# Post-norm stack of eight layers on one core: norm scaling moved from VectorE to ScalarE in three stages, one transfer stage dropped, several loads reordered

### Which function is being tuned?

```python
x = _layernorm(x + L0_attn(x))   # softmax attention, 16 heads of 8
x = _layernorm(x + L0_ffn(x))    # 8 experts, each token goes to 2 (top_k softmax weights)
x = _layernorm(x + L1_attn(x))   # one head; softmax over the queries (axis=1), scale 1/128
x = _layernorm(x + L1_ffn(x))    # sigmoid(xr @ Wr.T) * (relu(xk @ Wk.T)**2 @ Wv.T), token shift
x = _layernorm(x + L2_attn(x))   # causal softmax attention, 16 heads
x = _layernorm(x + L2_ffn(x))    # as L1_ffn
x = _layernorm(x + L3_attn(x))   # linear attention, phi = elu + 1, causal running sums
x = _layernorm(x + L3_ffn(x))    # 16 experts, top-1, capacity 320 of 4096 tokens
```

### Which lines change?

- Norm in combine, single and linear: ScalarE applies it (`norm_scale`: an activation with a scale and a bias per token). GpSimd also computes that bias, -mean times rstd, in two more small operations.
- Between the first experts and the single stage, ScalarE writes the normed sequence directly into `xs`, where TensorE transposes it; the DMA from `xg` to `xs` goes away there. Combine and single are interleaved with a lag of 5 steps and no longer 6.
- In single, ScalarE's norm stands behind the bias of k and q in the step; in the combined step, the norm of combine comes behind all of single's.
- In linear, ScalarE's norm stands behind the step's exponentials.
- List: the DMAs that clear the tails of the experts' rows are issued half by SyncE and half by ScalarE; the weights of the first three groups are loaded before the wait for the scattered rows.
- Start: the large load of x on ScalarE's queue comes behind the small weight loads.
- Heads with routing: in the last steps GpSimd does `norm_rstd` ahead of the scatters.

```diff
         def transpose_x(pe, q, done):
-            pe.wait_ge(x_loaded[q.slot], 16 * (done // SLOTS + q.turn + 1))
+            loads = done if done < SEQS else done - SEQS
+            if done == SEQS:
+                pe.wait_ge(mixed.ln_x, 2 * (q.n + 1))
+            else:
+                pe.wait_ge(x_loaded[q.slot], 16 * (loads // SLOTS + q.turn + 1))
...
-        def norm_rstd(pool, q, done, of=None):
+        def norm_rstd(pool, q, done, of=None, shift=False):
...
+            if shift:
+                nc.gpsimd.tensor_scalar(of.ve[q.slot][:, :, 1:2], of.mv[q.slot][:, :, 0:1], -1.0, None,
+                                        ALU.mult).then_inc(of.ln_ve, 1)
+            pool.wait_ge(of.ln_ve, 3 * (done + q.n) + (2 if shift else 3))
+            scale = nc.gpsimd.tensor_tensor(of.rstd[q.slot][:, :, :], of.ve[q.slot][:, :, 0:1],
+                                            half[:, :].unsqueeze(2), ALU.pow)
+            if not shift:
+                scale.then_inc(of.ln_rs, 1)
+                return
+            scale.then_inc(of.ln_ve, 1)
+            pool.wait_ge(of.ln_ve, 3 * (done + q.n) + 3)
+            nc.gpsimd.tensor_tensor(of.shift[q.slot][:, :, :], of.ve[q.slot][:, :, 1:2], of.rstd[q.slot][:, :, :],
+                                    ALU.mult).then_inc(of.ln_rs, 1)
+
+        def norm_scale(act, q, done, of=None, bank=None, rows=None):
+            of = of or every
+            act.wait_ge(of.ln_rs, done + q.n + 1)
+            for t in range(2):
+                row = of.res[q.slot][:, t:t + 1, :] if bank is None else bank[:, t * P:t * P + P].unsqueeze(1)
+                to = rows[:, t:t + 1, 0:D] if rows is not None else xg[:, bass.ds(2 * q.n + t, 1), :]
+                nc.scalar.activation(to, row, ACT.Identity, bias=of.shift[q.slot][:, t, :],
+                                     scale=of.rstd[q.slot][:, t, :]).then_inc(of.ln_x, 1)
...
@@ heads_pool
             def step(at):
+                draining = at(0) is None
+                if draining and (q := at(5)):
+                    norm_rstd(pool, q, n)
...
-                if (q := at(5)):
+                if not draining and (q := at(5)):
                     norm_rstd(pool, q, n)
...
@@ single_scalar
                         nc.scalar.activation(kq[q.slot % 2][:, i, :], p1[:, i * S:i * S + S], ACT.Identity,
                                              bias=col(b)).then_inc(kq_sb, 1)
-            sweep(act, 6, step)
+                if (q := at(4)):
+                    norm_scale(act, q, n, bank=(po0, po1)[q.slot % 2])
+            return step
...
@@ single_vector
-                if (q := at(4)):
-                    norm_apply(dve, q, n, bank=(po0, po1)[q.slot % 2])
                 if (q := at(3)):
                     norm_stats(dve, q, n, bank=(po0, po1)[q.slot % 2])
...
@@ linear_scalar
                     nc.scalar.activation(el[s][:, :], low[s][:, :], ACT.Exp, scale=-1.0).then_inc(el_sb, 1)
+                if (q := at(3)):
+                    wait(act, xrt_ps, a + q.back(3))
+                    wait(act, rows_moved[q.slot], 32 * (SEQS // SLOTS) + 16 * q.turn)
+                    wait(act, scattered[q.slot], 64 * (SEQS // SLOTS) + 32 * q.turn)
+                    norm_scale(act, q, n, rows=rows3[q.slot])
...
@@ linear_vector
-                if (q := at(3)):
-                    wait(dve, xrt_ps, a + q.back(3))
-                    wait(dve, rows_moved[q.slot], 32 * (SEQS // SLOTS) + 16 * q.turn)
-                    wait(dve, scattered[q.slot], 64 * (SEQS // SLOTS) + 32 * q.turn)
-                    norm_apply(dve, q, n, rows=rows3[q.slot])
                 routing(None, 7)
                 if (q := at(2)):
                     dve.wait_ge(y3_ps, q.n + 1)
+                    wait(dve, ln_x, 2 * (n + q.back(3)))
...
-        def list_sync(sp):
-
-            sp.wait_ge(list_sb, 1)
-            for e in range(E0):
+        def list_tails(eng, of):
+
+            eng.wait_ge(list_sb, 1)
+            for e in of:
...
@@ experts_sync
             if first:
                 sp.wait_ge(list_sb, LIST)
+                for i in range(EARLY):
+                    load_weights(i, sp.value_load(g_exp[0:1, i:i + 1], min_val=0, max_val=E0 - 1))
...
+        AFTER = 5
+
+        def combine_scalar(act, a, then=None):
+            def step(at):
+                if then:
+                    then(behind(at, AFTER))
+                if (q := at(4)):
+                    if then:
+                        wait(act, xt_ps, SEQS + q.back(3))
+                    norm_scale(act, q, a, mixed, rows=xs[q.slot] if then else None)
+            sweep(act, 6 + AFTER if then else 5, step)
+
...
@@ combine_vector
                 if then:
-                    then(behind(at, 6))
-                if (q := at(4)):
-                    norm_apply(dve, q, a, mixed)
+                    then(behind(at, AFTER))
...
@@ scalar
             act.dma_start(row1[:, :], rows).then_inc(w_in, 16)
-            act.dma_start(xg[:, 2 * FIRST:, :], x[2 * FIRST:].rearrange("t p d -> p t d")).then_inc(x_in, 16)
             act.dma_start(rw0[:, :], router0).then_inc(w_in, 16)
...
                 act.dma_start(wo[t * LD:t * LD + LD, :], wo_l3).then_inc(w_in, 16)
+            act.dma_start(xg[:, 2 * FIRST:, :], x[2 * FIRST:].rearrange("t p d -> p t d")).then_inc(x_in, 16)
             heads_scalar(act, 0, 0, False, True)
+            act.wait_ge(consts, CONSTS)
+            list_tails(act, range(E0 // 2, E0))
             mixing_weights(act)
             experts_scalar(act, 0, S, NG, True)
-            single_scalar(act, N, N)
+            combine_scalar(act, 0, then=single_scalar(act, N, N))
...
-            linear_scalar(act, 5 * N, N)
+            linear_scalar(act, 5 * N, 5 * N, N)
             experts_scalar(act, NG, CAP3, E3, False)
+            combine_scalar(act, N)
```

More of the change, by code:

```diff
@@ L95, in __init__ @@
         self.mv, self.ln_mv = slots("mv", [P, 2, 2]), sem("ln_mv" + name)
-        self.ve, self.ln_ve = slots("ve", [P, 2, 1]), sem("ln_ve" + name)
+        self.ve, self.ln_ve = slots("ve", [P, 2, 2]), sem("ln_ve" + name)
         self.rstd, self.ln_rs = slots("rstd", [P, 2, 1]), sem("ln_rs" + name)
+        self.shift = slots("shift", [P, 2, 1])
         self.ln_x = sem("ln_x" + name)
@@ L289, in load_x @@
         def load_x(sp, q, done, normed):
-            if normed == "mixed":
-                wait_apart(sp, mixed.ln_x, 2 * (q.n + 1), passed)
-            else:
[L295 to L301, removed]
+            if normed:
+                wait_apart(sp, ln_x, 2 * (normed - SEQS + q.n + 1), passed)
+            else:
+                sp.wait_ge(x_first, 16)
+                if not (isinstance(q.n, int) and q.n < FIRST):
+                    sp.wait_ge(x_in, 16)
             wait_apart(sp, xt_ps, done + q.back(3), passed)
@@ L335, in norm_apply @@
-        def norm_apply(dve, q, done, of=None, bank=None, rows=None):
+            nc.gpsimd.tensor_scalar(of.ve[q.slot][:, :, 0:1], of.mv[q.slot][:, :, 1:2], EPS, None,
+                                    ALU.add).then_inc(of.ln_ve, 1 if shift else 3)
+            if shift:
+                nc.gpsimd.tensor_scalar(of.ve[q.slot][:, :, 1:2], of.mv[q.slot][:, :, 0:1], -1.0, None,
+                                        ALU.mult).then_inc(of.ln_ve, 1)
+            pool.wait_ge(of.ln_ve, 3 * (done + q.n) + (2 if shift else 3))
@@ L336, in norm_apply @@
+        def norm_apply(dve, q, done, of=None):
             of = of or every
@@ L338, in norm_apply @@
             for t in range(2):
-                row = of.res[q.slot][:, t:t + 1, :] if bank is None else bank[:, t * P:t * P + P].unsqueeze(1)
-                to = rows[:, t:t + 1, 0:D] if rows is not None else xg[:, bass.ds(2 * q.n + t, 1), :]
-                nc.vector.tensor_scalar(to, row,
+                nc.vector.tensor_scalar(xg[:, bass.ds(2 * q.n + t, 1), :], of.res[q.slot][:, t:t + 1, :],
                                         of.mv[q.slot][:, t, 0:1], of.rstd[q.slot][:, t, :],
@@ L1082, in linear_tensor, with linear_scalar @@
             sweep(pe, 8, step)
-        def linear_scalar(act, g, a):
+        def linear_scalar(act, g, n, a):
             def step(far):
@@ L1192, in step @@
                 if (q := at(3)):
-                    norm_rstd(pool, q, n)
+                    norm_rstd(pool, q, n, shift=True)
             sweep(pool, 9, step)
@@ L1433, in list_vector @@
             assert done[0] == LIST
-        def list_sync(sp):
-            sp.wait_ge(list_sb, 1)
-            for e in range(E0):
-                c = sp.value_load(count_i[0:1, e:e + 1], min_val=0, max_val=CAP0)
-                sp.dma_start(xs0[bass.ds(c + e * ROOM0, S), :].rearrange("(p r) d -> p (r d)", p=P),
-                             zt[:, 0:2 * RW]).then_inc(tails, 16)
+        def list_tails(eng, of):
+            eng.wait_ge(list_sb, 1)
+            for e in of:
+                c = eng.value_load(count_i[0:1, e:e + 1], min_val=0, max_val=CAP0)
```

(31 more changed lines are left out.)

### What did one profiled run look like?

One profiled execution on the slowest core, in us unless ns is written; L12 is line 12 of the kernel. 1 busy time (PEld: TensorE's weight loads), 2 busy tenths in 40 slices (PEclk: granted clock), 3 DMA queues, 4 the chain that ended last, 5 costly groups with the idle time before them and its releaser, 6 DMA issues.

```text
span 1385.7 us, 33056 instructions
## 1 busy us (share of the span) xinstructions
PE 1085.7 (78%) x9594; PEld 737.6 (53%) x9623; DVE 842.1 (61%) x3277; ACT 643.3 (46%) x1505; POOL 374.5 (27%) x602
## 2 busy tenths in 40 slices
PE   3998999886399994777778989998877889729940
PEld 1334444433288883676645555555566678616720
DVE  2788999994323334985645766767445577742237
ACT  2486777764244441554325655665633433204410
POOL 4001333334344444332200000000012133333553
PEclk9999999998599997999968999999999755559975
DMA  4322333311566777210032221221010011034523
GB/s 142 81 70 75 91 88 89 82 33 47 165 189 205 205 204 244 85 42 31 29 84 60 61 61 45 62 62 36 18 35 32 23 41 42 32 110 119 163 64 91
DMA packets 146573, 119.22 MB, mean 86 GB/s; under 512 B 16657, under 2 KB 134674, under 8 KB 146322
## 3 DMA queue, kind: packets, MB, share of 16 engines
q1 hardware_dynamic: 137488, 101.27, 25.7%
q0 software_dynamic: 7168, 14.37, 3.1%
q10 hardware_dynamic: 1794, 2.02, 0.5%
HBM read 47.26 MB, written 23.41 MB: 51 GB/s over the span
## 4 chain that ended last, share of the span: by engine, by line
PE 51%; DVE 20%; issue 11%; POOL 6%; DMA 4%; ACT 4%; SPq 2%; ACTq 1%; DVEq 1%; POOLq 0%; another core or an unknown queue 0%
PE po L1531 7%; PE po L475 5%; PE pm L438 5%; PE pt L1525 4%; PE pm L1525 4%; DVE xg L341 3%; POOL rstd L332 3%; PE pm L425 3%; PE p L394 3%; DVE mx L656 3%; DVE st L320 2%; DVE mv L323 1%; PE p L537 1%; PE p L572 1%; PE p L515 1%
## 5 line engine op out<-in xcount | busy, mean ns | idle before, releaser
L656 DVE TENSOR_REDUCE mx<-pm 128x2 f32<-128x512 f32 (+1 forms) x512 | 304.5, 618 | 117.4 <-PE pm L451 73.8
L600 ACT ACTIVATE ex<-pt 128x512 f32<-128x512 f32 (+1 forms) x512 | 268.8, 547 | 164.7 <-PE pt L444 87.1
L329 POOL TENSOR_SCALAR ve<-mv 128x2 f32<-128x2 f32 x96 | 22.3, 232 | 645.8 <-DVE mv L323 645.7
L438 PE MATMUL pm<-ks,qs 64*128 64x256 bf16 (+1 forms) x1024 | 173.0, 260 | 8.8 <-DVE mx L656 5.2
L444 PE MATMUL pt<-qs,ks 64*128 64x256 bf16 (+1 forms) x1024 | 164.9, 251 | 0.6 <-ACT ex L600 0.3
L1605 POOL DMA_INDIRECT result<-ye,to_row x128 | 122.5, 957 | 152.7 <-issue 108.1
L475 PE MATMUL po<-ex,va 128*32 128x256 f32 (+1 forms) x2048 | 153.2, 371 | 6.0 <-issue 6.0
L438 PEld LDWEIGHTS pm<-ks,qs 64*128 64x128 bf16 x1024 | 74.2, 98 | 88.7 <-issue 52.2
L1531 PE MATMUL po<-he,we 128*128 128x256 f32 (+1 forms) x448 | 112.9, 395 | 0.6 <-DVE yt L1569 0.4
L425 PE MATMUL pm<-hide_q,half_id 64*128 64x256 bf16 (+1 forms) x512 | 88.6, 259 | 16.2 <-DVE mx L656 9.5
L1531 PEld LDWEIGHTS po<-he,we 128*128 128x128 f32 x448 | 85.1, 190 | 19.2 <-DVE yt L1569 0.6
(11 more groups left out here) (294 smaller groups left out, 2468.2 us busy)
## 6 DMA issues: line engine op xcount, KB each, us to landing
we<-in_pack SPq DMA_DIRECT2D x40, 514.5 KB, 3.6
xs<-xg SPq DMA_DIRECT2D x96, 128.0 KB, 2.0
qs<-parts SPq DMA_DIRECT2D x192, 64.0 KB, 2.0
ks<-parts SPq DMA_DIRECT2D x192, 64.0 KB, 2.0
we<-in_pack SPq DMA_DIRECT2D x16, 512.0 KB, 3.6
xe<-sorted SPq DMA_DIRECT2D x56, 132.0 KB, 2.2
yr<-result SPq DMA_DIRECT2D x48, 128.0 KB, 2.2
xr<-xg SPq DMA_DIRECT2D x32, 128.0 KB, 2.3
```

What stands on the lines that cost most here:

```text
L438: last_m = pe.matmul(mine[:, e * S + k0:e * S + k1], queries, keys[:, k0:k1], start=not causal, stop=e == 1 or not causal)
L600: nc.scalar.activation(ex[j % 2][:, :, :].rearrange("p (e g) k -> p g e k", g=2)[:, 1 - u, :, lo:S], pt[:, u, :].rearrange("p (b k) -> p b ...
L656: nc.vector.tensor_reduce(mx[q.slot % 2][:, qt, u, 2 * b:2 * b + 2], pm[:, u, :].rearrange("p (b k) -> p b k", k=S)[:, :, 0:hi], AX.X, ALU ...
```

### What were the times without the change?

| | before |
|---|---|
| time, median of 3 runs | 1383.71 us (1382.24 to 1388.69) |
| profiled execution, its own time | 1387.51 us |
| its span | 1385.7 us |
| busy in the span: TensorE / VectorE / ScalarE / GpSimd | 1085.7 / 842.1 / 643.3 / 374.5 us |
| mean granted TensorE clock | 0.884 of full |

### Did it help?

Change in run time: +0.72%.

| | before | changed |
|---|---|---|
| time, median of 11 runs | 1389.06 us | 1397.03 us |
| ratio to before, 95% interval | 1 | 1.0072 (1.0051 to 1.0094) |
| span of the profiled execution | 1385.7 us | 1398.7 us |

The account below looks back on a forecast made before the run. In most stages touched, a chain of waits through several engines, VectorE among them, was taken to set the step. Terms 6 - 9 - 7 - 5 - 2.7 = -18 us gave 1366 us, range 1346 to 1384; faster 0.78, same 0.15, slower 0.07.

Parts of the forecast that it names:

- its balance for the one-head stage: Single: +12 us for the later norm, about 6 us given back at the stage's start, net +6 us.
- Single, the later norm: Single: ScalarE's norm starts 1.0 us later behind the bias of k and q; some 12 of 16 steps pay, +12 us.
- Single, the clock: Single: longer loop idles TensorE, its clock falls, +25 us, kernel 1391 us; not summed; slower overall given 0.07.
- Single, the start: Start of single: dropping the transfer into the slots and one step of lag gives back about 6 us.
- Linear: Linear: the norm leaves VectorE, said to carry the step; 0.60 us for some 15 steps, -9 us.
- Last combine: Last combine: sixteen norms leave busy VectorE, -9 us; GpSimd nears 1.5 us a sequence, so -7 us taken.
- Start: Kernel start: VectorE's idle 7.72 us for a small weight load shrinks until constants and the large weight load bind, -5 us.
- list: End of the list: first expert's weights, loaded early, no longer delay its matmuls after its input is ready, -2.7 us.
- the earlier rstd in the routing: Routing drain: the earlier rstd gains nothing, as GpSimd's scatters bound it, 0 us.

### Why was the prediction wrong?

The main cause: the norm of the one-head stage (single) was put behind the exponentials and the bias of k and q in ScalarE's order. TensorE's next output matmuls wait for that norm, and what stands ahead of it needs TensorE's scores of the same step; so the loop through both engines became longer, TensorE stood idle longer, and its clock fell. The stretch with this stage went from 158.4 to 182.7 us. With the same norm on the same engine moved ahead of the exponentials the stretch took 156.6 us and the kernel 1368.5 us, 0.983 of the kernel before; with the norm back on VectorE, 157.8 us and 1373.0 us. By these two times all else in the change together is worth some -16 to -20 us; their traces, taken on the longest execution of each, show -9 and -6. That 1368.5 us lie near the forecast of 1366 is luck, as the terms below differ from those forecast.

The step of the prediction that failed is its balance for the one-head stage: +12 us for the later norm and -6 at the stage's start, net +6, with the fall of the clock left out of the sum. The stage measured +24.3. Two further terms were mis-sized, linear by 6 us and the last combine by 8 us. Point by point, from the traces:

- *Single, the later norm, forecast +12 us.* Right in mechanism and near in size. Steps went from about 5.25 to 6.15 us where the clock was full; eleven of them are 9.9 us.
- *Single, the clock, named as the way to the other side (+25 us, kernel 1391 us) and not summed.* It came, at a third of that size. Five of those eleven steps took 7.8 and not 6.15 us, the granted clock was 0.89 where it had been 1.00, and four matmuls took 1.22 us in the slow steps and 0.71 in the others: 5 times 1.65 is 8 us more. TensorE's wait ahead of these matmuls had gone from 1.33 to 2.15 us in a step. The Trainium skill says (TensorE: Matmul & The Clock Gate, section "What's actually happening") that the throttled clock is the default and activity releases it; the trace agrees as far as it goes: with the norm first and TensorE waiting 0.26 us at most, the clock was 1.00 all through the steady part.
- *Single, the start, forecast -6 us for the dropped transfer and the lag.* It did not come: from the first load of combine to the first norm of single took 33.1 us before and 33.8 after. The transfer is gone (the first transpose of the stage comes 8.0 us after that load, where it came 10.2 after it), but from that transpose to the first norm took 22.9 us before and 25.8 after. With the norm put ahead of the exponentials, or back on VectorE, the way from the load to the first norm still took 31.8 and 32.9 us, so the longer steps are not the reason; what takes the gain back stays open.
- *Not in the forecast: ScalarE's drain.* From single's last norm to the next heads took 55.2 us before and 59.6 after, since ScalarE does the last norms before it may begin mixing; with the norm on VectorE again it took 54.0, with the norm on ScalarE ahead of the exponentials 58.9.
- *Linear, forecast -9 us, 0.6 us in each step that VectorE was said to carry.* This mechanism failed: seven steps in the middle took 62.0 us before and 61.6 after, so VectorE's norm did not set them. TensorE was busy 56.4 us of them in both, at a granted clock of 0.58; that it sets the step is likely but no run tests it. The trace shows -2.6 in all. The last two norms come 5.3 us sooner, and the first four 1.9 us later, a part that varies by 8 us between kernels with the same code of linear. With the norm back on VectorE the kernel took 1.0145 and 1.0142 of before, with and without the bias on GpSimd, against 1.0072, which is 10 us more: 5.3 to 6.4 us for the last two norms, and a stop of VectorE of 3.7 us that the changed kernel does not have at that place. So the move itself is worth some 5 to 6 us, an estimate from these rows, and at the end of the stage only.
- *Last combine, forecast -7 us.* It lost 1.1. VectorE's new wait for a slot asks, in the first copy of the rolled loop, for the norm of the sequence just before and not of four back: `q.back(3)` gives back only as much as the loop's first pass allows, and the loop began at sequence 0. Two stops of 2.46 us each. With more steps unrolled ahead of the loop the stage took 40.2 us, so -3.8 without the stops; the rest of the forecast was too much, as GpSimd with its two added operations needs 1.68 us a sequence and not 1.5.
- *Start -5 and list -2.7, the earlier rstd in the routing 0.* Right in the main, and more than forecast: -10.5 together. The first transpose came 6.3 us earlier, the wait for the first expert's weights fell by 2.2 us, and 2.0 us more were gained between the two, where the reordered end of the routing was put at nothing and the split clearing of the tails was not named; no run separates these.

A norm of two tiles took ScalarE 0.82 to 0.90 us and VectorE 0.57 to 0.72. By the Trainium skill (ScalarE: Activation LUTs, section "What ACT_TABLE_LOAD costs") one such activation, with scale and bias from memory, would take about 479 ns, an estimate from its figures for the base, for each operand and for 128 elements; the trace of the changed kernel has medians of 472 ns from PSUM, and from SBUF 479 in linear, 486 in the last combine and 512 in the combine that runs with single, so it agrees within 7%.

### What carries over to other kernels?

When work moves to an engine with room, look at what it stands behind in that engine's order, not at that engine's busy share: place it ahead of whatever depends on the engine that waits for it. If the loop it closes contains TensorE, count the lower clock as part of the price: here 0.8 us more waiting in a step went with a granted clock of 0.89 in place of 1.00, and the lower clock took nearly as much time as the longer steps themselves (8 us and 10). Before a busy engine is relieved, see whether it sets the step: in linear VectorE did not. And where a wait replaces the order of one engine, work out what it asks for in every copy of a rolled loop, the first one above all.

### What was unexpected of the hardware?

TensorE's clock changed from step to step in a loop with idle times of 2.15 us ahead of the output matmuls in steps of 6.15 us: granted clock 0.89, and 1.00 in the same loop at about 5 us a step. VectorE stood still once for more than 3 us in linear in three kernels (3.34, 3.67 and 3.71 us), each with a norm put back into VectorE's program, one of them outside linear. It did so where its rolled loop jumps back, with no semaphore to wait for; in the changed kernel the same place took 0.32 us. In the two with the norm of linear back on VectorE, two packets start within the stop on a queue that the profile calls instruction. That the loop's instructions were loaded again is likely but not shown.
